# Group two's projections beside group one's second norm, and a down product with tokens stationary

### What is the reference?

```python
def xattn(x, y):                       # x: layernormed, (32, 64, 256); y: context (32, 64, 128)
    q = ln(x @ Wq + bq) per head       # 16 heads of 16
    k, v = ln(y_main @ Wk + bk), y_main @ Wv + bv            # first 48 rows of the context
    k_dca, v_dca = ln(k part), v part of y_dca @ Wkv_dca     # last 16 rows
    ctx = softmax(q k / 4) v + softmax(q k_dca / 4) v_dca
    return ctx @ Wo + bo

def ffn(x):                            # 32 experts, inner width 96, combine weights from the 8 best
    c = combine(softmax(x @ gate_weight.T))
    for e in range(32):
        g, u = split(x @ w_gu[e].T)
        acc += (silu(g) * u) @ w_d[e].T * c[:, e]
    return acc

x = x + xattn(layernorm(x), ctx)
return x + ffn(layernorm(x))
```

### Which lines change?

The q and k projections of group one (`project_q(1, h)`, `project_k(1, b)`), their squares and their sums move from behind the router of group zero to beside group zero's second norm, and their head norms follow before the first slots, with a seed of ScalarE (logarithm, exponential) and one Newton round in place of three rounds on VectorE. The attention steps of group one go five slots earlier, the later ones stretched out (`first_slots`). The down product takes the tokens as the stationary operand and accumulates tokens by features, so that VectorE adds the residual straight from PSUM. The first norm of the later groups is applied on ScalarE. In the start some calls change places.

```diff
+def first_slots(steps):
+    moved = {}
+    for k in sorted(steps):
+        if k >= 9:
+            to = k - 5 if k < 32 else min(k, 28 + (k - 32) * 3 // 2) if k < 48 else k + 1
+            moved.setdefault(to, []).extend(steps[k])
+    return moved
...
-            def norm_next():
-                act.wait_ge(sem["shift"], 1)
-                act.wait_ge(sem["qT"], 2)
-                for t in range(TILES):
-                    ins = A.activation(xn[:, t, :], x1[:, TILES + t, :], ACT.Identity, scale=rl[:, 0, t:t + 1],
+            def norm_next(g, h):
+                act.wait_ge(sem["shift"], g)
+                act.wait_ge(sem["qT"], 2 * g)
+                for t in (2 * h, 2 * h + 1):
+                    ins = A.activation(xn[:, t, :], x1[:, TILES * g + t, :], ACT.Identity, scale=rl[:, 0, t:t + 1],
                                        bias=nw[:, 0, 72 + t:73 + t])
...
ScalarE, the start
             query_squares(0, 0)
             query_squares(0, 1)
+            rsqrt(3, 0, 64, rs[:, 0, :])
+            keys(0, 0)
+            keys(0, 1)
+            rsqrt(4, 68, 72, rl[:, 0, :])
             high_weights("wv", "wr_in", 16, W_VM, W_O)
-            keys(0, 0)
-            rsqrt(3, 0, 64, rs[:, 0, :])
-            rsqrt(4, 68, 72, rl[:, 0, :])
-            keys(0, 1)
...
-            for c in range(5):
+            for c in range(3):
                 split_high(c)
             exps(0, 0)
-            norm_next()
+            split_high(3)
+            split_high(4)
             exps(0, 1)
+            norm_next(1, 0)
+            norm_next(1, 1)
...
             x_high(1, 0)
+            x_high(1, 1)
+            split_high(6)
             rsqrt(5, 0, 2, rl[:, 1, 0:2])
-            x_high(1, 1)
+            key_squares(1, 0)
+            key_squares(1, 1)
             rsqrt(6, 2, 4, rl[:, 1, 2:4])
-            A.preload_act_table_set("exp_and_others")
+            query_squares(1, 0)
             x2_high(0, 0)
             x2_high(0, 1)
+            query_squares(1, 1)
             logit_exp(0)
+            rsqrt(7, 0, 128, rs[:].rearrange("p i n -> p (i n)"))
+            A.preload_act_table_set("exp_and_others")
             early_stored()
             gate_tanh(0)
...
VectorE
+            def add_tiles(u, a, b):
+                V.tensor_tensor(y_out[:, a:b, :], ACC.rearrange("p m (t d) -> p (m t) d", d=D)[:, a:b, :],
+                                x1[:, TILES * u + a:TILES * u + b, :], ALU.add).then_inc(sem["y_sum"], 1)
+            def finish(u, h):
                 dve.wait_ge(sem["down"], CHUNKS * (u + 1))
...
             query_norm(0, 0)
             query_norm(0, 1)
-            variance(4, mv[:, 0, :, 1], 1.0, LN_EPS, 68, 72)
-            values(0, 0)
             first_queries(0)
             first_queries(1)
+            values(0, 0)
             values(0, 1)
+            moments1(1, 1)
+            variance(4, mv[:, 0, :, 1], 1.0, LN_EPS, 68, 72)
...
             x2_low(0, 0)
             x2_low(0, 1)
-            x_low(1, 0)
-            x_low(1, 1)
+            key_sums(1, 0)
+            key_sums(1, 1)
+            query_sums(1, 0)
             router_max(0)
+            query_sums(1, 1)
+            dve.wait_ge(sem["qss"], 4)
+            variance(7, heads_var, 1.0 / HD, HEAD_EPS, 0, 128)
             router_top(0)
...
             router_weights(0)
-            query_sums(1, 0)
-            query_sums(1, 1)
+            early_stored()
+            gated(0)
+            polish(7, heads_rs, 0, 128)
+            key_norm(1, 0)
+            key_norm(1, 1)
+            shared_up(0)
+            query_norm(1, 0)
+            query_norm(1, 1)
...
-                        if k == 5 and u:
-                            store_acc(u - 1)
-                        if k in late and u:
-                            finish(u - 1, late[k])
+                        if k in (5, 6) and u:
+                            finish(u - 1, k - 5)
...
TensorE, the down product
-                    wait("acc_sb", 2 * u)
-                for m in range(KC):
-                    f = slice(m * P, (m + 1) * P)
-                    ins = split_product(ACC[:, m, :], (w[:, 0, f], w[:, 1, f]), (h_hi[i % 3][:], h_lo[i % 3][:]),
-                                        j == 0, j == CHUNKS - 1)
+                    wait("y_sum", 2 * u)
+                for t in range(TILES):
+                    f = slice(t * P, (t + 1) * P)
+                    ins = split_product(ACC[:, t // 2, t % 2 * D:(t % 2 + 1) * D], (h_hi[i % 3][:, f], h_lo[i % 3][:, f]),
+                                        (w[:, 0, :], w[:, 1, :]), j == 0 and t % 2 == 0, j == CHUNKS - 1 and t % 2 == 1)
...
-            def finish(u):
-                pe.wait_ge(sem["acc_sb"], 2 * u + (2 if u < LAST else 1))
-                if u < LAST - 1:
-                    pe.wait_ge(sem["s_sub"], 2 * (u + 2) + 2)
-                for h in range(2):
-                    if u == LAST:
-                        pe.wait_ge(sem["acc_sb"], 2 * u + h + 1)
-                        pe.wait_ge(sem["acc_b"], h + 1)
-                    for p in range(2):
-                        for m in range(KC):
-                            t = 2 * h + p
-                            ins = T.transpose(AT[:, Y0 + h, (p * KC + m) * P:(p * KC + m + 1) * P],
-                                              acc_sb[:, m, t * P:(t + 1) * P], ident)
-                    ins.then_inc(sem["yT"], 1)
...
TensorE, the start
             scores(0, 0)
+            busy(12)
             scores(0, 1)
...
             project_o(0, 0)
             project_o(0, 1)
-            busy(4)
-            busy(9, "res", 2)
+            project_k(1, 0)
+            project_k(1, 1)
+            project_q(1, 0)
             x2_transposes(0, 0)
-            busy(3)
+            busy(3, "x_lo", 4, FF[:, 1, :])
             x2_transposes(0, 1)
-            busy(4)
+            project_q(1, 1)
             logits(0)
             up(0, 0, 0)
             up(0, 0, 1)
-            project_q(1, 0)
-            project_q(1, 1)
-            project_k(1, 0)
+            busy(16, bank=FF[:, 3, :])
             combined_transposes(0)
-            project_k(1, 1)
             for c in range(SPREAD):
                 spread(c)
+            k_transposes(1)
```

More of the change, by code:

```diff
@@ L162, in build @@
         "s s_sub s_exp s_rcp prob prob_b pT pT_sb ctx c_hi c_lo o res xn2 x2T x2_hi x2_lo logit l_sub l_exp kept comb "
-        "cT c_sb c_out gate up tanh gt uc h hi lo down acc_sb yT y_sum y_st const vb_in wq_in wk_in wr_in q_centred "
-        "k_mean k_centred wq_hi wk_hi wv_hi wo_hi wq_lo wk_lo wv_lo wo_lo wk_bias wq_bias wo_bias ones zero_v par_k split_hi split_lo ring_hi up_lo dn_lo dve pool hold down_m acc_b y_end h_end lo_end "
+        "cT c_sb c_out gate up tanh gt uc h hi lo down down_t h_end lo_end y_sum y_st y_end const vb_in wq_in wk_in wr_in q_centred "
+        "k_mean k_centred wq_hi wk_hi wv_hi wo_hi wq_lo wk_lo wv_lo wo_lo wk_bias wq_bias wo_bias ones zero_v par_k split_hi split_lo ring_hi up_lo dn_lo dve pool hold "
         "par_in q_mean var ln seed shift pT_b first ones_in sel_in spread spread_sb")
@@ L174, in build, with query_sq, x2_turned @@
     s_ws = [nc.alloc_semaphore(f"s_ws{i}") for i in range(EARLY_RING)]
+    def query_sq(g, h):
+        return xn[:, 2 * h:2 * h + 2, :].rearrange("p a d -> p (a d)") if g == 1 else sq[h][:]
+    def x2_turned(g, h):
+        return AT[:, (X0, Y0)[h], :] if g else FF[:, 2 + h, :]
     def raw_of(c):
@@ L296, in results, with last_results @@
                 sp.dma_start(out[:, u * TILES:(u + 1) * TILES, :], y_out[:]).then_inc(sem["y_st"], 16)
+            def last_results(h, name):
+                t = slice(2 * h, 2 * h + 2)
+                sp.wait_ge(sem["y_sum"], 2 * LAST + h + 1)
+                sp.dma_start(out[:, LAST * TILES + 2 * h:LAST * TILES + 2 * h + 2, :], y_out[:, t, :]).then_inc(sem[name], 16)
             for a in (0, 2):
@@ L339, in _ @@
                         values_load(u + 1)
-                    if j == 11 and u > 0:
+                    if j == 4 and u > 0:
                         results(u - 1)
-            for h in range(2):
[L343 to L346, removed]
+            last_results(0, "y_st")
+            last_results(1, "y_end")
             sp.wait_ge(sem["y_st"], 16 * GROUPS)
@@ L418, in _ @@
             normalise(0, 0, 1)
-            for c in range(5, EARLY):
-                split_low(c)
             pool.wait_ge(sem["prob"], 2)
-            pool.wait_ge(sem["split_lo"], EARLY)
+            pool.wait_ge(sem["prob_b"], 2)
             low_bias("wq", B_Q, (32,))
@@ L425, in _ @@
             context_low(1)
+            for c in range(5, EARLY):
+                split_low(c)
             steps = {28: [(normalise, 0, 0)], 31: [(normalise, 0, 1)]}
+            tables = (first_slots(steps), steps, steps)
             for u in range(GROUPS):
@@ L436, in _ @@
                             hidden_low(i - 1)
-                        for step, *arg in steps.get(k, ()) if u < LAST else ():
```

(116 more changed lines are left out.)

71 lines of the change are left out of this document (29 added, 42 removed).

### What did one profiled run look like?

The page is one execution under the profiler, slowest core; times in us unless marked ns, Lnnn a source line. Parts: engine busy times, 40 slices in busy tenths (PEclk is TensorE's granted clock), DMA queues, the critical chain, the costliest instruction groups (busy, mean ns, idle before and its releaser), DMA issues.

```text
span 580.9 us, 10170 instructions
## 1 busy us (share of the span) xinstructions
PE 542.8 (93%) x3690; PEld 451.8 (78%) x3690; DVE 384.5 (66%) x751; ACT 220.4 (38%) x392; POOL 315.1 (54%) x246
## 2 busy tenths in 40 slices
PE   7867988998989999999999999999999899999996
PEld 7866866776868877878887887878887688888885
DVE  6898788899686857789465747489265824342334
ACT  3573335364433533443332333443322223222231
POOL 3077014589577564548454354548444466566652
PEclk9979999999998999999999999999999999999999
DMA  8369637586767578997656568798656769889881
GB/s 292 125 214 356 230 95 220 134 274 231 262 225 255 191 256 251 261 263 236 192 178 187 171 172 250 214 246 254 183 181 184 220 196 271 260 245 292 258 220 37
DMA packets 84305, 127.55 MB, mean 220 GB/s; under 512 B 7424, under 2 KB 42400, under 8 KB 84256
## 3 DMA queue, kind: packets, MB, share of 16 engines
q1 hardware_dynamic: 81664, 123.77, 70.3%
q10 hardware_dynamic: 2592, 3.15, 1.6%
HBM read 103.55 MB, written 23.33 MB: 218 GB/s over the span
## 4 chain that ended last, share of the span: by engine, by line
PE 68%; DVE 22%; issue 4%; DMA 3%; ACT 2%; SPq 1%; DVEq 0%
PE FF L1165 18%; PE FF L1167 17%; PE FF L1166 17%; DVE prob L895 2%; PE AT L1166 2%; PE AT L1167 2%; PE AT L1165 2%; PE AT L1328 2%; PE AT L1221 2%; PE AT L1310 2%; DMA w_dram<-up_w 2%; DVE prob L872 2%; PE AT L1285 1%; DVE nw L717 1%; DVE hid L1009 1%
## 5 line engine op out<-in xcount | busy, mean ns | idle before, releaser
L405 POOL TENSOR_TENSOR h_lo<-hid,h_hi 128x512 fp32r<-128x512 f32 x95 | 123.5, 1300 | 137.4 <-ACT h_hi L599 137.3
L401 POOL TENSOR_TENSOR hid<-t_gate,hid 128x512 f32<-128x512 f32 x95 | 125.0, 1316 | 90.5 <-DVE hid L1009 90.5
L1165 PE MATMUL FF<-x_hi,up_w 128*128 128x512 f32 x384 | 155.6, 405 | 14.2 <-DVE t_gate L993 9.2
L993 DVE SCALAR_TENSOR_TENSOR t_gate<-t_gate,FF 128x512 f32<-128x512 f32 x96 | 65.6, 683 | 132.7 <-ACT t_gate L587 132.5
L1166 PE MATMUL FF<-x_lo,up_w 128*128 128x512 f32 x384 | 150.6, 392 | 0.0
L1167 PE MATMUL FF<-x_hi,up_w 128*128 128x512 f32 x384 | 150.6, 392 | 0.0
L587 ACT ACTIVATE t_gate<-FF 128x512 f32<-128x512 f32 x96 | 57.5, 598 | 238.8 <-PE FF L1167 238.6
L1165 PEld LDWEIGHTS FF<-x_hi,up_w 128*128 128x128 f32 x384 | 72.6, 189 | 35.1 <-issue 11.2
L1167 PEld LDWEIGHTS FF<-x_hi,up_w 128*128 128x128 f32 x384 | 72.5, 189 | 15.7
L1166 PEld LDWEIGHTS FF<-x_lo,up_w 128*128 128x128 f32 x384 | 72.7, 189 | 12.9
L1009 DVE TENSOR_TENSOR hid<-FF,cb 128x512 f32<-128x512 f32 x96 | 66.2, 689 | 18.1 <-PE FF L1167 14.1
(11 more groups left out here) (177 smaller groups left out, 760.7 us busy)
## 6 DMA issues: line engine op xcount, KB each, us to landing
up_w<-w_dram SPq DMA_DIRECT2D x79, 512.0 KB, 5.2
dn_w<-w_dram SPq DMA_DIRECT2D x79, 256.0 KB, 4.9
cb<-c_dram SPq DMA_DIRECT2D x63, 192.0 KB, 4.1
w_dram<-up_w SPq DMA_DIRECT2D x17, 512.0 KB, 4.1
wr<-w_ffn SPq DMA_DIRECT2D x21, 384.0 KB, 4.8
cb<-c_dram SPq DMA_DIRECT2D x62, 128.0 KB, 4.0
w_dram<-ws SPq DMA_DIRECT2D x7, 768.0 KB, 8.9
w_dram<-dn_w SPq DMA_DIRECT2D x17, 256.0 KB, 4.1
```

The costliest lines, as they stand in the source:

```text
L401: G.tensor_tensor(hid[i % 2][:], t_gate[i % 2][:], hid[i % 2][:], ALU.mult).then_inc(sem["h"], 1)
L405: G.tensor_tensor(h_lo[i % 3][:], hid[i % 2][:], h_hi[i % 3][:].bitcast(F32), ALU.subtract)\
L993: V.scalar_tensor_tensor(t_gate[i % 2][:], t_gate[i % 2][:], 1.0, G_BANK, ALU.add, ALU.mult)\
L1165: T.matmul(dst, left[0], right[0], start=first, stop=False)
```

### How long did it take before?

| what | value |
|---|---|
| time, median of 3 runs | 587.65 us (587.31 to 588.67) |
| the profiled execution's own time | 582.91 us |
| its span | 580.9 us |
| TensorE busy | 542.8 us, 93% |
| VectorE busy | 384.5 us, 66% |
| ScalarE busy | 220.4 us, 38% |
| GpSimd busy | 315.1 us, 54% |
| TensorE busy, 80 to 100 us | 16.16 of 20.00 us |
| TensorE busy, 480 to 560 us | 80.00 of 80.00 us |
| TensorE waits for the gated product of VectorE | 9.2 us in 8 waits |

### What was expected?

Behind the start TensorE was taken to set the pace, VectorE interrupting only at head norms and softmax. Terms 5.6 - 3 - 1.8 - 3.5 - 1.5 - 1.5 + 1.5 = -4.2 us; forecast 583.8 us, 8 in 10 between 578.5 and 589.5.

### Did it help?

Slower: a run takes 0.6% more time than it did.

The changed kernel takes 590.12 us (median of 8, 587.02 to 593.16) against 587.13 us before (median of 8, 582.69 to 588.67): ratio 1.006, 95% interval 1.0034 to 1.0085. It is slower by 0.6%, where 583.8 us was forecast.

What follows compares the result with a forecast made beforehand.

Steps and rivals of the forecast that it cites:

- attention five slots sooner and stretched, with norm one on ScalarE: Group one's attention steps in the expert slots: earlier, stretched slots and the first norm on ScalarE save about 1.5 us.
- gross terms: Down product: twelve matmuls for six +5.6 us over 96 chunks, transposes gone about -3 us, shorter end -1.8 us.
- the adds at the group starts: Inner groups: result adds share VectorE's slots with head norms and the next down product waits for both, +1.5 us.
- the head norms with a seed of ScalarE: Group one's head norms on VectorE: ScalarE seed, one Newton round and norms finished sooner, -3.5 us.
- the reordered start: Start of the kernel: query seed before the keys and queries before the values, about -1.5 us.
- count nothing for the projections leaving the gap of the router: Start, router gap: projections leave, but the router's chain on VectorE fills the gap anyway, so no time was counted.
- The strongest way to the other side: Router-bound early stretch, adds holding three group starts: only 3 + 1.8 saved against 5.6 + 3, 591 us; slower overall 0.19.

### Why was the prediction wrong?

The forecast was 4.2 us less than before, 583.8 us; measured were 590.1 us, 0.6% more than before. (587.65 less 4.2 is 583.45; the rest up to the stated 583.8 has no term.) By ratios to the kernel before, the down product is worth nothing (1.0), start, head norms and the first norm on ScalarE together a gain of 0.4%, and the move of the slots a loss of 1.0%.

**The main cause: moving group one's attention five slots sooner, forecast as a gain of 1.5 us, cost about 6 us.** A slot is a third of a chunk of the experts, and the steps of the next group's attention stand in such slots. With these slots alone put back the changed kernel took 583.5 us in place of 590.1 (6.6 us; 5.9 by the ratios), and was faster than the kernel before (ratio 0.9959, 0.9927 to 0.9991). The step that failed was the term "attention five slots sooner and stretched, with norm one on ScalarE: about -1.5 us": it took earlier slots as relief for the places where softmax piles up on VectorE, and did not ask what already stood in the slots that the steps move into. The statistics and the scale of the first norm of group two, counted from zero, stand in slots 11 to 13 and did not move; the score maxima and subtractions moved to slots 12 to 19, in among them. The subtraction ended 4.1 us after TensorE had reached the second half of the scores, and TensorE, which takes its matmuls in order, stood still with expert products behind it. The granted clock fell within it or right behind it: its mean from 100 to 115 us was 0.93, 0.91 and 0.77 in the three traces with this wait, and 1.00 in the four without. With that norm put to slots 36 to 38 the wait was 0.9 us and the kernel took 586.8 us.

**The later part of the moved attention cost about as much.** With softmax sums and all that follows left in the old slots the kernel took 587.6 us, and the wait of 2.8 us for the copy of the transposed probabilities was gone. In the changed trace ScalarE gets to this copy (at 140.49 us) only behind the rounding of a chunk's hidden values (139.95), and that behind a product of GpSimd (138.48) which stands behind a 3.0 us normalisation of probabilities (135.56). That this order on GpSimd is what makes the second wait was only read from the trace, not tested.

**The down product (tokens stationary, adds straight from PSUM) was judged well in its gross terms, and too dear in sum.** Forecast: 5.6 us more matmul time, 3 us of transposes and 1.8 us at the end saved, 1.5 us new for the adds at the group starts, +2.3 us together. In the trace twelve matmuls take 1.43 us against 1.36 for six, 0.07 in each of 96 chunks, 6.7 us; the way from the last down matmul to the end of the adds fell from 2.6 to 0.7 us. The adds hold TensorE for 0.4 us in all, where 1.5 was forecast. With the down product alone changed the kernel took 586.7 us, ratio 1.0 (0.9971 to 1.0029): a wash. The terms as read from the traces still add up to +2.2 us (6.7 - 3 - 1.9 + 0.4), more than the 1.7 us that this interval allows; what made up for the difference stays open.

**Start and head norms gave a gain, but about half of what was forecast.** The forecast was 3.5 us for the head norms with a seed of ScalarE and 1.5 us for the reordered start; the kernel with the slots put back is 0.4%, 2.4 us, faster than before, although it also has the new down product. In its trace the stretch from chunk 1 to chunk 3 takes 7.4 us in place of 12.4. The two waits of TensorE there, 1.5 and 2.2 us, behind the three Newton rounds and the key norms, are gone; that is the 3.5 us of the forecast. Of the other 1.3 us a part is only moved: the transposes of the normed keys (0.85 us) now stand before chunk 1. What was gained there had been lost ahead of it: at chunk 1 that trace is 4.8 us behind the kernel before, up to 3.4 of them through the clock (0.83 on average from 60 to 80 us), and at chunk 3 it is only 0.2 us ahead. The step that fell short was to count nothing for the projections leaving the gap of the router: steps of group one now stand on VectorE before group zero's residual. This is read from the traces, not tested. The first expert product starts 2.4 us later in the changed kernel, and TensorE is busy 15.80 us of the 20 from 60 to 80 us against 18.92 before (dummy matmuls counted in both).

Behind this idle time all four traces that have the new start without extra dummy matmuls show a fall of the granted clock between 60 and 100 us to half, 1.2 in place of 2.4 GHz, from 3.4 to 5.2 us of lost clock in that stretch by their windows (mean 0.83 over 20 us is 3.4); the kernel before has 1.00 from 60 to 100 us. The new start is not the only way to such a fall: the kernel with the down product alone, with the start of before, has 0.91 from 80 to 100 us, 1.8 us lost. Start, norms ahead and the first norm on ScalarE were not run apart.

The Trainium skill tells of such a pattern in "TensorE: Matmul & The Clock Gate", section "A second HAM failure mode: psum-queue depth-cycling": in a kernel of another kind, short idles between groups of matmuls make the clock go back and forth between half and full. The traces agree as to the two levels, and for the falls named here as to idle time ahead of them; but the changed kernel also has 0.50 from 324.6 to 328.0 us after 12.6 us in which TensorE was busy for 12.42, so not every fall has such idle time before it.

**The strongest way to the other side was named wrongly.** It had the time at 591 us by a start bound by the router, so that none of its gains come, and by adds that hold the down product at three group starts. The number is near by luck: the adds cost 0.4 us, and with start and adds as changed the kernel with unmoved slots was faster than before. Only the doubt about the start was in part right.

### What carries over to other kernels?

When steps of one stage are moved to earlier slots, list for each engine what already stands in the target slots, and ask of each wait of the engine that sets the pace how much other work now stands between its two ends; total busy time says nothing on it (VectorE had 20 us less to do here and was waited for longer). Work with no near reader, such as the norm of the group after next, belongs behind a step for which the busiest engine stands still: putting that norm later made the kernel about 3 us faster. A bundle of changes should be timed part by part: this one held a gain of 0.4% that one of its parts turned into a loss of 0.6%.

### What did the runs show that was not expected?

- Filling the idle time of the start did not pay. With 18 more dummy matmuls there the kernel took 589.6 us against 590.1. In the one trace of it, which is that of its slowest run, the granted clock stayed at 1.00 from 60 to 100 us but was 0.77 from 100 to 115 and 0.86 from 130 to 155 us; over its twelve runs the mean clock was even above that of the changed kernel, 0.984 against 0.981.
- A wait costs more than its length when the clock falls behind it: behind the 4.1 us wait for the subtraction the changed kernel lost another 1.7 us to half clock (from 113.0 to 116.4 us; estimate, half of that stretch).
- The scatter of the changed kernel between runs is largely that of the granted clock: of its eight runs the quickest (587.02 us) had a mean of 0.985 and the slowest (593.16 us) 0.976. One profiled execution can so be several us off the median; the pair of traces here differed by 6.8 us in span, the medians by 3.0.
- A matmul of 256 columns costs a little over half of one of 512: 0.119 us against 0.227 us from start to start. Twelve in place of six are 0.07 us more in a chunk, 6.7 us over 96 chunks.
